# The counting row in PSUM, the one-hot in two halves, and GGNN turns of four items

**Profile.** The page is one execution under the profiler, slowest core; times in us unless marked ns, Lnnn a source line. Parts: engine busy times, 40 slices in busy tenths (PEclk is TensorE's granted clock), DMA queues, the critical chain, the costliest instruction groups (busy, mean ns, idle before and its releaser), DMA issues. The chain is left out here.

```text
span 12520.5 us, 167508 instructions
## 1 busy us (share of the span) xinstructions
PE 6112.7 (49%) x61543; PEld 5177.5 (41%) x61544; DVE 5297.4 (42%) x6502; ACT 1478.8 (12%) x4112; POOL 5191.9 (41%) x6039
## 2 busy tenths in 40 slices
PE   4666679953332333232222233676998234344343
PEld 3333379941222222222222222576997233333333
DVE  7888878842111111011101111897886412222223
ACT  3666500000000000000000000121000100000000
POOL 1111100003766666656676665001000166566764
PEclk7777789976665666566656666557999566666666
DMA  1000032222211111211111111663222122122221
GB/s 40 0 0 0 13 88 82 82 85 73 58 55 43 55 54 54 57 49 42 43 46 43 42 42 37 225 260 127 92 94 73 34 64 61 55 60 60 65 62 56
DMA packets 323302, 804.88 MB, mean 64 GB/s; under 512 B 157396, under 2 KB 196094, under 8 KB 303518
## 3 DMA queue, kind: packets, MB, share of 16 engines
q1 hardware_dynamic: 148126, 429.92, 10.2%
q0 software_dynamic: 153216, 312.49, 9.6%
q10 hardware_dynamic: 21888, 61.54, 1.3%
HBM read 721.60 MB, written 81.99 MB: 64 GB/s over the span
## 5 line engine op out<-in xcount | busy, mean ns | idle before, releaser
L974 POOL DMA_INDIRECT ggnn_edges_G<-trans_d,ggnn_edges_rid x3136 | 3134.3, 999 | 953.0 <-issue 936.3
L1066 PE MATMUL ggnn_edges_PS<-ggnn_edges_OH,ggnn_edges_G 128*128 128x128 f32 x6272 | 1104.7, 332 | 3103.0 <-issue 1608.2
L1066 PEld LDWEIGHTS ggnn_edges_PS<-ggnn_edges_OH,ggnn_edges_G 128*128 128x128 f32 x6272 | 1017.5, 245 | 3199.1 <-issue 3198.8
L974 POOL DMA_INDIRECT mpnn_edges_G<-msg_d,mpnn_edges_rid x1568 | 1593.8, 1016 | 517.9 <-issue 499.0
L1033 DVE TENSOR_TENSOR acc<-acc,ggnn_edges_PS 128x128 f32 x224 | 64.6, 288 | 2889.0 <-DMA gcn_edges_wgt<-wgt_d 2250.5
L1050 PE MATMUL mpnn_edges_PS<-wt_late,mpnn_edges_at 128*128 128x256 f32 x1568 | 544.2, 510 | 916.8 <-issue 470.7
L616 ACT ACTIVATE prep_OJF<-prep_OJ,prep_fld 128x98 bf16<-128x98 bf16 x3136 | 849.0, 362 | 575.2 <-DVE prep_OJ L672 575.2
L1050 PEld LDWEIGHTS mpnn_edges_PS<-wt_late,mpnn_edges_at 128*128 128x128 f32 x1568 | 401.0, 263 | 1045.6 <-issue 510.0
L820 PE MATMUL prep_PS<-prep_OJF,prep_OHr 128*128 128x490 bf16 x1582 | 580.8, 549 | 226.2 <-DVE prep_OHr L699 226.2
L1021 DVE TENSOR_TENSOR mpnn_edges_G<-mpnn_edges_G,mpnn_edges_PS 128x1792 f32<-128x1792 f32 x112 | 226.3, 2020 | 1018.1 <-DMA mpnn_edges_G<-msg_d,mpnn_edges_rid 792.1
L1066 PE MATMUL mpnn_edges_PS<-mpnn_edges_OH,mpnn_edges_G 128*128 128x128 f32 x3136 | 449.0, 296 | 414.3 <-issue 273.3
(11 more groups left out here) (444 smaller groups left out, 10461.0 us busy)
## 6 DMA issues: line engine op xcount, KB each, us to landing
ba_rows<-slot_d SPq DMA_DIRECT2D x50, 3136.0 KB
HB<-slot_d SPq DMA_DIRECT2D x50, 1568.0 KB
heads_rows<-slot_d SPq DMA_DIRECT2D x50, 1568.0 KB
ggnn_edges_G<-trans_d,ggnn_edges_rid POOLq DMA_INDIRECT x3136
mpnn_edges_at<-in_edge_attr SPq DMA_DIRECT2D x112, 448.0 KB
trans_d<-gcn_edges_tb ACTq DMA_DIRECT2D x49, 512.0 KB, 2.7
trans_d<-ggnn_edges_tb ACTq DMA_DIRECT2D x49, 512.0 KB
mpnn_edges_G<-msg_d,mpnn_edges_rid POOLq DMA_INDIRECT x1568
```

The lines of the kernel that those rows point to most:

```text
L974: pool.indirect_dma_start(G[:, s, c, :], None, table, bass.IndirectOffsetOnAxis(ap=rid[:, s, c:c + 1].bitcast(U32), axis=0)).then_inc(gath ...
L1066: mm = pe.matmul(wp[s % 2], G[:, s, c, :], OH[:, s % 2, c, :], start=c == 0, stop=c == GC - 1)
```

**Old kernel.**

| what | value |
|---|---|
| time, median of 3 runs (lowest to highest) | 12589.79 us (12561.12 to 12597.57) |
| profiled execution: its time, its span | 12522.28 us, 12520.5 us |
| busy: PE, DVE, ACT, POOL | 49%, 42%, 12%, 41% |
| granted TensorE clock, mean | 0.687 |
| the two GGNN passes | about 2960 to 7840 us of the span, 112 items each |
| the MPNN pass | the end of the span, 112 items |

**Reference program.**

```python
# GGNN, for l in range(2):
trans = jnp.einsum('nh,tdh->tnd', h, edge_W[l])
msgs = trans[edge_type, src]
agg = jax.ops.segment_sum(msgs, dst, num_segments=num_nodes)
h = jax.nn.relu(_gru_cell(agg, h, ...))
# MPNN
msg_in = jnp.concatenate([node_state[src], edge_state, g_edges], axis=-1)
messages = _linear(jax.nn.relu(_linear(msg_in, Wm1, bm1)), Wm2, bm2)
aggregated = jax.ops.segment_sum(messages, dst, num_segments=num_nodes)
```

**Modification.**

`count` is a copy of the counting row in the unused ends (columns 448 to 511) of PSUM banks 5 and 7, 64 numbers in each, made once a pass by VectorE. The one-hot is made by two operations, each of which reads its half of `count` and writes half the columns. The second product buffer moves from bank 7 to bank 4. Both GGNN passes have `sl` = 4 instead of 8. `HW_` is 448, `P` 128, `SL` 4.

```diff
+HP = P // 2
...
-                wp = [PS[:, 6, 0:P], PS[:, 7, 0:P]]
+                wp = [PS[:, 6, 0:P], PS[:, 4, 0:P]]
+                count = PS[:, 5:8:2, HW_:512]
...
-                        first = 0
+                        V.tensor_copy(count, iota_row[:].rearrange("p (a n) -> p a n", a=2)).then_inc(chain, 1)
+                        first = 1
                         if not rest:
                             V.memset(acc[:], 0.0).then_inc(chain, 1)
-                            first = 1
-                            dve.wait_ge(chain, first)
-                        else:
+                            first = 2
+                        dve.wait_ge(chain, first)
+                        if rest:
                             dve.wait_ge(dsts_in, 32 if weighted else 16)
...
-                                oh = V.scalar_tensor_tensor(
-                                    out=OH[:, s % 2], in0=over(dst_of[:, ds(g[s] * GC, GC)], P), scalar=itm[:, s, 0:1],
-                                    in1=rows(iota_row[:], GC), op0=ALU.subtract, op1=ALU.is_equal)
+                                for a in range(2):
+                                    oh = V.scalar_tensor_tensor(
+                                        out=OH[:, s % 2, :, a * HP:(a + 1) * HP], in0=over(dst_of[:, ds(g[s] * GC, GC)], HP),
+                                        scalar=itm[:, s, 0:1], in1=rows(count[:, a, :], GC), op0=ALU.subtract, op1=ALU.is_equal)
...
-            aggregate(f"ggnn{l}_edges", trans_d[l].rearrange("n (t f) -> (n t) f", t=T), row_d, stage, sl=2 * SL)
+            aggregate(f"ggnn{l}_edges", trans_d[l].rearrange("n (t f) -> (n t) f", t=T), row_d, stage, sl=SL)
```

**Predicted.** The prediction took GpSimd's gathers, 17.5 us an item, to set the pace of the edge passes. Taking off stalls and the turn-of-four gain, 12590 - 154 - 103 - 70 = 12263, say 12260 us, range 12060 to 12480.

**Outcome.** The kernel now needs 2.6% more time.

The kernel after took 12903.99 us (median of 8 runs, 12880.11 to 12909.06) against 12576.92 us (8 runs, 12551.22 to 12617.6): a ratio of 1.0255, 95% interval 1.0237 to 1.0272. It is 327 us slower.

What follows compares the result with a forecast made beforehand.

Steps and rivals of the forecast that it cites:

- GpSimd sets the pace and VectorE idles: Edge passes: an item costs GpSimd 14 indirect gathers, 17.5 us, while VectorE needs some 2.4 us and idles.
- The stalls are worth 154 + 103 us: Gathers held up during the one-hot: ending the stalls gains 154 us in the GGNN passes, 103 us in the MPNN pass.
- An operand in PSUM does not stall GpSimd: MPNN pass: 0.92 us an item is about half of one 1.78 us stall, so VectorE's operation reading PSUM stalls nothing.
- The halves cost 0.2 us, off the path: One-hot in two halves: costs VectorE perhaps 0.2 us an item, without lengthening the kernel.
- Turns of four gain about 70 us: GGNN chunks: GpSimd's wait falls from some 50 to about 45 us, 14 x 5 = 70 us gained, sign uncertain.
- The way to the other side, 12900 us: GGNN half turns: slow TensorE items stop GpSimd some 10 us, 112 times, plus longer stages: 12900 us; any slower outcome 0.07.

**Why the prediction was wrong.**

The main cause of the 2.55% is that reading the counting row from PSUM took away the hold that the one-hot from SBUF had put on GpSimd, and with it a break in which the other engines moved on. GpSimd does not set the pace of the edge passes by itself: while it issues gathers without a break, TensorE and VectorE come to crawl, GpSimd's buffers stay full, and it stands. The row in PSUM alone, one operation and turns of eight kept, made the kernel 1.0297 times as long, and a pause of some 2 us per item put into the changed kernel's gathers brought it to 0.9617 (each against the kernel before on the same chip).

That the hold worked as a break is read from traces: at a chunk's end, with gathers of 2.08 and 1.62 us beside the one-hot from SBUF, the last addition came 3.19 us behind the one before it, and 56.84 us behind it where the row in PSUM had taken the holds away. Two other causes can be set aside. Reading PSUM does not cost the time by itself, since with the pause the changed kernel, which reads PSUM, is as fast as the kernel before (0.9617 and 0.9645). Nor does TensorE's clock: the mean granted clock in the GGNN passes was 0.60 before and 0.61 after (a mean of its two levels, as a share of the higher), and in the MPNN pass 0.66 and 0.64, where TensorE's busy time did not grow (1029 and 1003 us).

Point by point:

- *GpSimd sets the pace and VectorE idles.* This step failed. GpSimd worked about 291 of a chunk's 342 us, which looked like a bound, but it spent the rest waiting for late additions, and VectorE's idle time was in part the crawl: in the kernel after an addition whose product was done at 4634.84 us began at 4680.63. With the pause alone the kernel before became 0.9645 times as long, although GpSimd had more to do.
- *The stalls are worth 154 + 103 us.* The size held: the gathers got 158 and 112 us shorter. They were worth nothing in the end, since GpSimd's idle time before the items grew by 241 and 369 us.
- *An operand in PSUM does not stall GpSimd.* Right: the mean gather fell from 999 to 949 ns and from 1016 to 945. The Trainium skill, in "SBUF — State Buffer", section "SBUF: two separate sides", says that VectorE and GpSimd share a port pair that one of them locks for a whole instruction; VectorE does so with two inputs in SBUF, against a GpSimd instruction that reads SBUF. By that rule the hold goes with one input in PSUM, and the trace agrees: a gather beside the one-hot from SBUF took 2.73 us, and one beside the one-hot with the row in PSUM 0.94 us.
- *The halves cost 0.2 us, off the path.* The size was right, 2 x 1.144 against 2.09 us. With the row in PSUM no further cost is seen either: 1.0278 with two operations, the moved product buffer and turns of eight, against 1.0297 with one operation. But "off the path" does not hold in general: two operations from SBUF, alone, made the kernel 1.0100 times as long.
- *Turns of four gain about 70 us.* Not borne out, as the prediction allowed when it called the sign uncertain: alone they made the kernel 1.0091 times as long, and beside the row in PSUM they make no clear difference (1.0255 with turns of four, 1.0278 with turns of eight). GpSimd fills four buffers in some 70 us, which is about as long as VectorE was idle before a turn's first addition (62.29 us), and then stops, for 12.38 us in that turn; in the GGNN passes its waits for records rose from 23 in the kernel before to 52 in the kernel after.
- *The way to the other side, 12900 us.* It named the mechanism, an item that takes TensorE 60 us while gathers run, and any slower outcome was given a chance of 0.07. That its time agrees with the measured 12904 us is partly luck: it put all of the loss into the GGNN passes' half turns, while 2781 - 2522 = 259 us of the 378 us between the two profiles lie in the MPNN pass. The sign of it was in the trace of the kernel before: 1608.2 us of waits at issue before the product's matmuls in the GGNN passes.

What stays open is by which way gathers slow the other engines, whether the gap itself helps or the lower rate of gathers, and why a second operation from SBUF, alone, costs 1%. In the stretch shown the gaps are between instructions, not in them. The Trainium skill, in "Runtime: NRT & Kernel Launch", section "Instruction fetch mechanics", says that each engine's sequencer fetches its instructions through a DMA queue of its own and that a branch can make it wait for one; a late fetch could look like these gaps. The profile speaks against it as far as its records go: in the GGNN passes of the kernel after, with 523 waits at issue before the product, the instruction queues moved 3 and 4 packets (packets, MB, share):

```profile
q8 instruction: 3, 0.05, 0.0%
q14 instruction: 4, 0.03, 0.0%
```

**What to carry to other kernels.**

A busy engine with the largest share is not yet the bound: ask what ends its idle time, and whether the engines it waits for are slow because of it. Where TensorE's matmuls come singly with gaps at issue while GpSimd gathers, try a short pause in the gathers before taking away what interrupts them; here it was worth 3.5 to 4%, and taking the interruption away cost 3%. Test each part of a change alone, since the parts here (turns of four 1.0091, a second operation 1.0100, the row in PSUM 1.0297) do not add up to the whole (1.0255).

**What the runs showed of the hardware.**

Under unbroken gathers, about 1.25 us from one to the next, TensorE ran 48 records at full pace and then, in the turn shown, one every 2.1 to 3.5 us, and VectorE began an addition some 46 us after its product was done. The crawl outlasted the last gather's 4681.22 us by some 7 us. One gap of 2.2 us in 14 gathers was enough to let all 28 records run in 4.99 to 6.08 us in the items shown, and TensorE's waits at issue in the GGNN passes fell from 1608.2 to 10.5 us in the kernel before and from 1267.4 to 101.0 us in the changed one. A one-hot in two halves from SBUF, with the same number of elements, held GpSimd less than one operation: mean gather 959 ns against 999 in the MPNN pass and 973 against 997 in the GGNN passes.
